# Attention on one core: output sums in three PSUM banks in turn, one bank for the spread reciprocals, two DVE operations at other places in the block, and attention loops of three engines written out

**Profiler page.** The page is one execution under the profiler, slowest core; times in us unless marked ns, Lnnn a source line. Parts: engine busy times, 40 slices in busy tenths (PEclk is TensorE's granted clock), DMA queues, the critical chain, the costliest instruction groups (busy, mean ns, idle before and its releaser), DMA issues.

```text
span 648.4 us, 11441 instructions
## 1 busy us (share of the span) xinstructions
PE 605.9 (93%) x3021; PEld 288.2 (44%) x3022; DVE 459.9 (71%) x1083; ACT 410.4 (63%) x1115; POOL 260.5 (40%) x203
## 2 busy tenths in 40 slices
PE   9979999999998999997899999999998999995997
PEld 7435444444443444442444444444443444443443
DVE  5897885666676778787788888888886554567333
ACT  4867345555563678788999999999995452531200
POOL 0480014244510355656877777777773000004000
PEclk9999999999998999999999999999999999995999
DMA  7911102444420298976999989899899656310001
GB/s 262 421 70 65 66 1 88 156 162 162 162 83 16 49 215 176 226 178 125 191 181 182 170 168 170 171 169 172 161 176 241 214 193 254 151 50 1 1 2 65
DMA packets 179603, 93.43 MB, mean 144 GB/s; under 512 B 170344, under 2 KB 170472, under 8 KB 175728
## 3 DMA queue, kind: packets, MB, share of 16 engines
q1 hardware_dynamic: 178992, 91.97, 56.2%
q10 hardware_dynamic: 576, 1.05, 0.4%
HBM read 50.00 MB, written 1.05 MB: 79 GB/s over the span
## 4 chain that ended last, share of the span: by engine, by line
PE 33%; POOL 26%; issue 24%; DVE 11%; ACT 3%; DMA 2%; POOLq 1%; ACTq 0%; DVEq 0%; SPq 0%
PE bank L1304 29%; POOL arena L483 20%; POOL arena L473 5%; PE bank L1627 1%; DMA arena<-in_stream 1%; ACT bank L527 1%; PE bank L1661 1%; DVE arena L847 1%; DVE arena L839 1%; DVE arena L958 1%; DVE arena L882 1%; DVE arena L817 1%; DVE ln_st L811 1%; POOLq L482 1%; PE bank L1322 1%
## 5 line engine op out<-in xcount | busy, mean ns | idle before, releaser
L1304 PE MATMUL bank<-arena 128*128 128x512 f16 (+1 forms) x2448 | 547.5, 380 | 23.1 <-DVE arena L1129 12.9
L1304 PEld LDWEIGHTS bank<-arena 128*128 128x128 f16 (+1 forms) x2448 | 236.2, 98 | 312.4 <-issue 36.1
L483 POOL TENSOR_TENSOR arena<-arena 128x512 f16<-128x512 f32 x128 | 148.4, 1159 | 46.3 <-ACT arena L724 45.3
L729 ACT ACTIVATE arena<-arena,lift 128x512 f32<-128x512 f32 x128 | 92.1, 719 | 13.9 <-DVE lift L1151 9.9
L807 DVE SCALAR_TENSOR_TENSOR arena<-arena 128x512 f16<-128x512 f32 (+1 forms) x104 | 71.9, 744 | 35.3 <-ACT arena L507 35.3
L1148 DVE CUSTOM_DVE_ANT_0 arena<-bank,arena 128x512 f32<-128x512 f32 x128 | 87.6, 685 | 4.8 <-POOL arena L483 4.5
L507 ACT ACTIVATE arena<-arena 128x512 f16<-128x512 f32 (+1 forms) x104 | 57.9, 618 | 40.8 <-PE bank L1304 33.1
L724 ACT ACTIVATE arena<-arena 128x512 f16<-128x512 f32 x128 | 78.8, 616 | 0.0
L473 POOL TENSOR_TENSOR arena<-arena 128x512 f16<-128x512 f32 x32 | 44.7, 1397 | 68.7 <-DVE arena L1070 68.7
L527 ACT ACTIVATE bank<-bank 128x128 f32<-128x128 f32 x192 | 50.6, 264 | 28.2 <-PE bank L1304 23.1
L453 POOL TENSOR_TENSOR arena<-arena 128x1024 f32<-128x1024 f32 x11 | 26.0, 2360 | 48.7 <-ACT arena L607 48.7
(11 more groups left out here) (150 smaller groups left out, 506.9 us busy)
## 6 DMA issues: line engine op xcount, KB each, us to landing
arena<-in_stream SPq DMA_DIRECT2D x28, 1024.0 KB, 4.9
arena<-in_ffn_scale SPq DMA_DIRECT2D x11, 768.0 KB, 4.7
arena<-in_ffn_int SPq DMA_DIRECT2D x11, 512.0 KB, 3.4
arena<-arena SPq DMA_TRANSPOSE x160, 3.3
arena<-in_nat SPq DMA_DIRECT2D x2, 1024.0 KB, 9.4
arena<-in_stream SPq DMA_DIRECT2D x4, 256.0 KB, 5.8
arena<-in_stream ACTq DMA_DIRECT2D x4, 256.0 KB, 6.0
arena<-in_x SPq DMA_DIRECT2D x1, 1024.0 KB, 8.8
```

What stands on the lines that cost most here:

```text
L483: nc.gpsimd.tensor_tensor(p_nat[u][:, S2:2 * S2], xn[:, (u + 2) % 4, :], p_nat[u][:, 0:S2], ALU.subtract).then_inc(p_lo, 1)
L729: nc.scalar.activation(xn[:, (u + 2) % 4, :], xn[:, (u + 2) % 4, :], ACT.Exp, bias=lift[:, u % 4:u % 4 + 1], scale=-1.0, accum_out=psum_p[ ...
L1304: mm = nc.tensor.matmul(out_ap, w, m, start=start and n == 0, stop=stop and n == 3 * len(pairs) - 1, skip_group_check=True)
```

**Old kernel.**

| what | value |
|---|---|
| time, median of 3 | 649.45 us |
| the profiled execution's own time | 650.19 us |
| its span in the trace | 648.4 us |
| PE busy | 605.9 us (93%) |
| DVE busy | 459.9 us (71%) |
| ACT busy | 410.4 us (63%) |
| POOL busy | 260.5 us (40%) |
| attention, scores to last value sum | about 297 to 500 us of the span |
| granted clock in the attention | 1.00 |
| instruction fetches, both queues | 35 packets, 0.41 MB |

**Computes.**

```python
def _L1_xattn_ref(hidden_states, cross_attention_states, attention_mask, ...):
    q = (hidden_states @ q_proj_w.T).reshape(B, Q, 32, 128).transpose(0, 2, 1, 3)
    k = (cross_attention_states @ k_proj_w.T).reshape(B, KV, 8, 128).transpose(0, 2, 1, 3)
    v = (cross_attention_states @ v_proj_w.T).reshape(B, KV, 8, 128).transpose(0, 2, 1, 3)
    q = rmsnorm(q, q_norm_w)
    k = rmsnorm(jnp.repeat(k, 4, axis=1), k_norm_w)
    v = jnp.repeat(v, 4, axis=1)
    scores = jnp.einsum('bhqd,bhkd->bhqk', q, k) * scale + attention_mask
    attn = jax.nn.softmax(scores, axis=-1)
    out = jnp.einsum('bhqk,bhkd->bhqd', attn, v)
    return out.transpose(0, 2, 1, 3).reshape(B, Q, 4096) @ o_proj_w.T
```

**Patch.** The output sum of block n goes to bank 5 + n mod 3 instead of bank 6 + n mod 2, and the spread reciprocals always to bank 4. PE waits, ahead of a block's first chunk, for the o_lo of three blocks before instead of two, and ahead of a spread for the copy of the one before instead of two before. DVE issues o_lo after the fourth unit of a block instead of the third, the spread's copy after the second instead of the fourth, and the reciprocal after the third instead of the second. PE issues the spreads at other units, and that of the block before last after the loop. The loops of POOL, ACT and PE over the groups are written out.

```diff
--- before.py
+++ after.py
@@ -309,6 +309,10 @@
             if not (isinstance(count, int) and count <= 0):
                 eng.wait_ge(s, count)
 
+        def o_bank(g, pair):
+
+            return bank[5 + (2 * g + pair) % 3]
+
         def chunks(a):
             return a.rearrange("p (c n) -> p c n", c=C)
 
@@ -483,9 +487,8 @@
                 nc.gpsimd.tensor_tensor(p_nat[u][:, S2:2 * S2], xn[:, (u + 2) % 4, :], p_nat[u][:, 0:S2],
                                         ALU.subtract).then_inc(p_lo, 1)
 
-            with pool.Fori(0, G) as g:
-                for u in range(8):
-                    p_lo_part(8 * g + u, u)
+            for k in range(8 * G):
+                p_lo_part(k, k % 8)
 
 
             pool.wait_ge(o_out, T)
@@ -710,7 +713,7 @@
 
             def o_hi_part(g, pair):
                 act.wait_ge(o_scaled, 2 * g + pair + 1)
-                nc.scalar.activation(q_part(g, 0, pair * 512, 512), bank[6 + pair][:], ACT.Copy,
+                nc.scalar.activation(q_part(g, 0, pair * 512, 512), o_bank(g, pair)[:], ACT.Copy,
                                      scale=O_SCALE).then_inc(o_hi, 1)
 
             def p_hi_part(g, u):
@@ -735,10 +738,7 @@
                 if u % 4 == 1 and not (isinstance(g, int) and g < 2):
                     o_hi_part(g - 2, u // 4)
 
-            for g in range(2):
-                for u in range(8):
-                    attend(g, u)
-            with act.Fori(2, G) as g:
+            for g in range(G):
                 for u in range(8):
                     attend(g, u)
             p_hi_part(G - 1, 7)
@@ -1116,17 +1116,17 @@
             def spread_copy(g, pair):
                 dve.wait_ge(spread, 2 * g + pair + 1)
                 wait(dve, o_scaled, 2 * g + pair)
-                nc.vector.tensor_copy(inv_row[:], bank[4 + pair][:]).then_inc(spread_out, 1)
+                nc.vector.tensor_copy(inv_row[:], bank[4][:]).then_inc(spread_out, 1)
 
             def o_scale(g, pair):
                 dve.wait_ge(pv_done, 2 * g + pair + 1)
                 dve.wait_ge(spread_out, 2 * g + pair + 1)
-                nc.vector.tensor_tensor(bank[6 + pair][:], bank[6 + pair][:], inv_row[:],
+                nc.vector.tensor_tensor(o_bank(g, pair)[:], o_bank(g, pair)[:], inv_row[:],
                                         ALU.mult).then_inc(o_scaled, 1)
 
             def o_lo_part(g, pair):
                 dve.wait_ge(o_hi, 2 * g + pair + 1)
-                nc.vector.scalar_tensor_tensor(q_part(g, 1, pair * 512, 512), bank[6 + pair][:],
+                nc.vector.scalar_tensor_tensor(q_part(g, 1, pair * 512, 512), o_bank(g, pair)[:],
                                                O_SCALE, q_part(g, 0, pair * 512, 512), ALU.mult,
                                                ALU.subtract).then_inc(o_lo, 1)
 
@@ -1149,18 +1149,18 @@
                                                ALU.add, ALU.min, nmax[:, u % 4, 0:1]).then_inc(masked, 1)
                 dve.wait_ge(masked, k + 1)
                 nc.vector.tensor_reduce(lift[:, u % 4:u % 4 + 1], nmax[:, u % 4, :], AX.X, ALU.add).then_inc(lifted, 1)
-                if u == 5:
+                if u == 6:
                     invert(g, 0)
-                if u == 1 and not first:
+                if u == 2 and not first:
                     invert(g - 1, 1)
-                if u == 7 and not first:
+                if u == 5 and not first:
                     spread_copy(g - 1, 0)
                 if g >= 2:
-                    if u == 3:
+                    if u == 1:
                         spread_copy(g - 2, 1)
                     if u % 4 == 0:
                         o_scale(g - 2, u // 4)
-                    if u % 4 == 2:
+                    if u % 4 == 3:
                         o_lo_part(g - 2, u // 4)
 
             for g in range(G):
@@ -1507,9 +1507,9 @@
                 if c == 0:
                     for u in range(4 * pair, 4 * pair + 4):
                         pe.wait_ge(p_landed[u], 16 * (g + 1))
-                    wait(pe, o_lo, 2 * g + pair - 1)
+                    wait(pe, o_lo, 2 * g + pair - 2)
                 off = g * S2 + c * P
-                mm = three(bank[6 + pair][:], [((v_flat[0][:, bass.ds(off, P)], v_flat[1][:, bass.ds(off, P)]),
+                mm = three(o_bank(g, pair)[:], [((v_flat[0][:, bass.ds(off, P)], v_flat[1][:, bass.ds(off, P)]),
                                                 (turned[:, c, :], turned[:, KT + c, :]))],
                            start=(c == 0), stop=(c == KT - 1))
                 if c == KT - 1:
@@ -1517,19 +1517,19 @@
 
             def spread_sums(g, pair):
                 pe.wait_ge(inverted, 2 * g + pair + 1)
-                wait(pe, spread_out, 2 * g + pair - 1)
+                wait(pe, spread_out, 2 * g + pair)
                 for j in range(4):
                     u = 4 * pair + j
-                    mm = nc.tensor.transpose(bank[4 + pair][:, j * P:(j + 1) * P],
+                    mm = nc.tensor.transpose(bank[4][:, j * P:(j + 1) * P],
                                              inv_p[:, u:u + 1].broadcast_to([P, P]), ident[:])
                 mm.then_inc(spread, 1)
 
             def attend(g, par, u):
                 score(g, u)
-                if u == 2 and not (isinstance(g, int) and g == 0):
+                if u == 5 and g >= 1:
                     spread_sums(g - 1, 0)
-                if u == 6 and not (isinstance(g, int) and g == 0):
-                    spread_sums(g - 1, 1)
+                if u == 1 and g >= 2:
+                    spread_sums(g - 2, 1)
                 if u >= 4 and not (isinstance(g, int) and g == 0):
                     values(g - 1, 1 - par, 0, u - 4)
                 if u < 4 and not (isinstance(g, int) and g < 2):
@@ -1545,13 +1545,11 @@
                 attend(1, 1, u)
             for t in range(T):
                 pe.wait_ge(q_landed[t], 16 * KV)
-            with pe.Fori(1, G // 2) as m:
-                for par in range(2):
-                    for u in range(8):
-                        attend(2 * m + par, par, u)
+            for g in range(2, G):
+                for u in range(8):
+                    attend(g, g % 2, u)
             for g, pair in ((G - 2, 1), (G - 1, 0), (G - 1, 1)):
-                if g == G - 1:
-                    spread_sums(g, pair)
+                spread_sums(g, pair)
                 for c in range(KT):
                     values(g, g % 2, pair, c)
 

```

**Predicted.** It took a DVE-ACT chain of 6.19 us a block as the bound, with PE next at 5.62 us. Saving 13.2 us in 27 blocks, less 0.5 us at the end, took 649.45 to 636.8 us, between 633 and 643.

**After the run.** Run time went down by 1.6%.

| | before | after |
|---|---|---|
| median time | 648.90 us (4 runs) | 638.52 us (4 runs, 637.34 to 639.84) |
| ratio | | 0.9844 (95% interval 0.9821 to 0.9867) |
| profiled execution, and its span | 650.19, 648.4 us | 637.67, 635.9 us |

The account below looks back on a forecast made before the run.

Parts of the forecast that it names:

- the ring through DVE and ACT: Steady attention: DVE waits 0.93 us at o_lo for ACT's o_hi before masking the fourth unit, setting 6.19 us a block.
- What takes over: Steady attention after the change: PE's transposes and matmuls become the bound at 5.62 us, against DVE 5.26 and ACT 5.41.
- The third bank: Output sums in steady attention: a third bank takes o_lo off PE's path, where PE waited 0.42 us each time.
- The loops: Fetching written-out lists beside busy DMA: 1 us stall in each of 14 groups would give 651 us; slower, chance 0.03.
- The steady part's size: Steady attention: a block at 5.70 us saves 0.49 us, 13.2 us over 27 blocks; at most 15.4 us.
- The end: End of attention: one more spread behind the last score and a single spread bank may cost 0.5 us.

**Why the prediction was right, and where one term missed.**

The main cause: before the change, DVE and ACT waited for each other once in every block of four units. DVE stood 0.93 us ahead of the output's low part until ACT had made its high part, and only then masked the block's fourth unit. From the low part's start DVE worked without a pause to the lift (the bias of the exponential) of the next block's second unit, 401.55 to 405.85 us; that unit's exponential, a copy and the high part took ACT from 405.89 to 407.70; and then the next low part began. That round is the block of 6.19 us. The change puts a unit's mask (and the spread's copy) into that wait, and a third output bank keeps the later low part from holding TensorE. A block falls to 5.62 us in most of the stretch, the time from 648.9 to 638.5 us.

- **What bounds the kernel.** The prediction said that the ring through DVE and ACT sets 6.19 us a block. Right: with DVE's order of before put back into the changed kernel, three banks and all, the wait returned (0.9 us in each block), a block took 6.19 us again and the kernel 650.6 us.
- **What takes over.** The prediction said TensorE, at 5.62 us a block. Right: the trace shows 5.61 us from spread to spread without a gap, and DVE waits for scores 30 times. The Trainium skill, page "TensorE: Matmul & The Clock Gate", section "Wait — 56ns, not 53.3ns?", states 215.7 ns from start to start of warm matmuls with 512 columns; the trace agrees: 24 of them from 411.68 to 416.86 us, 215.8 ns each.
- **The third bank.** The prediction said that it takes the low part off TensorE's path, where TensorE had waited 0.42 us a block. Right, and once the low part is moved it is worth more than that: with the low part moved alone and two banks kept, the kernel took 666.5 us, 2.7% more than before. TensorE takes its list in order, so a first chunk that waits for a bank also holds back the next scores, and DVE then waits for these. The low part's move alone loses, and three banks with DVE's order of before gain nothing (650.6 us). With three banks and the spread's copy moved, but the low part at its old place, most of the gain is there (640.2 us); whether that would need the third bank was not tried.
- **The loops.** The prediction named fetching of the written-out lists as the strongest way to a slower kernel. Written out alone, the loops cost nothing: a ratio of 1.0002 (0.9989 to 1.0015). In the changed kernel nothing like the feared 1 us in each of 14 groups occurred either, as most blocks took TensorE's own 5.62 us; but the fetches fall together with delays of the transposes, which the points on the end take up.
- **The steady part's size.** Forecast 0.49 us for each of 27 blocks, 13.2 us; from first to last mask the traces show 15.0 us, since most blocks reached TensorE's 5.62 us and not the 5.70 that was allowed for.
- **The end, the term that missed.** The prediction allowed 0.5 us for the end, for one more spread and the single spread bank. It cost 4.3 us (12.5 us instead of 8.2 from the last mask to the last block's value sums), and by another mechanism. At 6.19 us a block the queue of DMA transposes kept pace: the last one was issued 0.19 us behind POOL's last low part. At 5.62 us it did not: matched one by one, transposes are issued 1.37 us apart when they queue, 5.5 us for four, so a block can work off only about 0.1 us of lag. The lag was about 3 us after the fast first groups, fell slowly to 2.9, and then rose four times by 0.8 to 0.9 us, to 4.3 at most. The last was issued at 479.84 us, 3.2 us after the low part's end at 476.65, and its data released TensorE 4.6 us later instead of 3.4. That is 3.0 + 1.2 us; why the last data took 1.2 us longer is not shown. With transposes of half the data the end was 8.3 us and the kernel took 632.7 us: the transposes' part in the longer end is shown. The single spread bank, which the prediction had in mind, costs at the end with the low part at its old place, where TensorE waited 3.4 us for the copy. The prediction had the DMA engines' 90% busy share in its text and drew from it only instruction fetches, not that the transposes themselves would come near their limit when everything else ran 10% faster.
- **What raised the lag.** Each of the four rises is one transpose that held the queue for 2.0 to 2.2 us instead of 1.33, and within 0.2 us of its start an instruction packet stands on queue q8. These lines after the change are one such transpose, the packet in the window from 451 to 452 us, and TensorE, whose wait ended when this transpose's data landed (455.91 us):

```profile
451.44 2.11 SPq L397 DMA_TRANSPOSE arena<-arena  x1
...
q8 instruction: 1, 0.02, 6.1%
...
456.15 1.46 PE L1304 MATMUL bank<-arena 128*128 128x512 f16 x6 [0.65 <-DMA arena<-arena]
```

  From 315 to 475 us the written-out lists have six q8 packets and six transposes of over 1.5 us, one by each; the kernel before has one of either from 315 to 484 us. With the loops written out alone there are six as well, at no cost, as each block then left the queue 0.7 us. The last five of the changed kernel together held the queue 3.4 us longer than 1.33 each, about as much as the 3.0 us by which the last transpose was late. That this is the cause of the 3.0 us is an estimate: no run takes the fetches out of the changed kernel.
- **How far luck helped.** The forecast of 636.8 us lies 1.7 us from the measured 638.5 because two misses partly cancel: 1.8 us too little for the steady part, 3.8 us too little for the end.

The Trainium skill, page "DMA: Bandwidth & Descriptors", section "Silent corruption: two transposing streams in flight at once", says that transposes of two streams, such as those issued from SP and those from ACT, can silently corrupt each other when in flight together. No run here shows that; it bears on the obvious remedy, sharing them out over SP and ACT, which was not tried.

What stays open: most blocks took 5.62 us to the very end, but from spread to spread five took 5.70 to 6.47. In three of these TensorE waited 0.70, 0.30 and 0.65 us (until 330.92, 432.88 and 456.15 us), each time until about 0.25 us after the landing of a transpose that had held the queue for 2.0 us or more; with transposes of half the data no steady block shows such a wait. For the rest, among them a block of 5.87 us at 405 us, the trace does not show a wait that accounts for it.

**What to carry to other kernels.**

When no engine is full and each shows a short wait in every round, follow the ring of releases once round and add it up through every engine, with all that in-order queues place behind a waiting instruction; then move work that is ready into the wait, and give the buffer that the moved work holds longer one more copy. Moving the low part without the buffer cost 2.7% here, the buffer without any move gained nothing. Before booking the gain, ask of each service that was nearly busy (here the transposes, 1.37 us of queue for every unit, which took 1.55 us before and 1.4 us after) what its backlog will be at the new pace: it is paid at the end of the stage. And test a side effect again in the fast kernel: the written-out lists cost nothing where the queue had room, and seem to cost something where it had none.

**What the runs showed of the hardware.**

- A transpose of 128 x 1024 in float16 held SyncE's queue for 1.24 us (median) in the kernel before, where most came one by one, and 1.33 us after, where they queued. With half the data it was still 1.26 us, while issue to landing fell from 3.4 to 2.5 us (medians): halving the data did not halve the issue.
- Fetched instructions and transposes met: in each of the six traces with written-out lists, six instruction packets stand on queue q8 during the steady transposes, and a transpose that started within 0.9 us of each held SyncE's queue for 1.5 to 2.5 us; in the two traces with loops it was one packet and one transpose (2.25 and 2.09 us). Only one transpose of over 1.5 us (1.51) stands without such a packet.
- After the same 3.22 us of idle TensorE early in the program, the granted clock fell to 0.50 (1.2 GHz) in six of the eight profiled executions, and not in two. Columns of both windows: from and to, length, busy us of PE, PEld, DVE, ACT, POOL with counts, then clock. With one part moved alone, and after the change:

```profile
46.00:52.00 6.00, 5.32 (x22) 2.88 (x22) 5.20 (x10) 2.41 (x10) 0.09 (x1) 0.72 0.00 0
```

```profile
46.00:52.00 6.00, 5.34 (x29) 3.01 (x30) 5.65 (x12) 4.00 (x18) 0.07 (x1) 1.00 0.00 0
```

  The first finished 22 matmuls in these 6 us, the second 29. Against the kernel before, where the clock fell too (20 matmuls in this window), TensorE after the change is 0.3 us ahead at 47 us and 1.9 us ahead at 55 us: the missed fall is worth about 1.6 us. Such falls are a part of the 1 to 5 us by which executions of one kernel differ here.
- In the end of the attention after the change TensorE stood still twice (1.2 and 0.7 us), the clock fell to 0.50 from 478.4 to 481.8 us, and twelve matmuls took 4.44 us instead of 2.75. It cost nothing, as the last transpose landed later:

```profile
478.40:481.80 3.40, 3.40 (x10) 1.22 (x8) 0.98 (x2) 0.00 (x0) 0.00 (x0) 0.50 1.30 193
```
